# First row's preparation beside the setup without a barrier, and the next row's box sums and raw inputs moved in the order

## The diff under test

The setup becomes pieces that stand in the engines' orders of row 0, with semaphores of their own in place of one count and a barrier. On SP the small inputs, row 0's boxes, context and tokens now come ahead of the weights. The weights land in `kT` and `vv`, the small tables in `qhl`, no longer in `feat`. ACT splits the high halves between the passes of row 0's preparation, DVE the low ones, and DVE makes `kron` with three wide operations in place of 48 narrow ones. The product of `bv` and `wo` moves on PE behind row 0's keys. For every later row, SP issues the boxes and then the context ahead of the loads of units 6 and 7, POOL sums the boxes ahead of the context's split, and `FIRST` goes from 31 to 32. `turn_pool`, `abs_act`, `log_act`, `turn_act`, `clip_dve` and `round_dve` hold the steps that stood in the `prepare_` functions, unchanged; `scales_dve` makes `qscal` and `sep_w`, `bias_rows_dve` the rows of `bg`.

```diff
             LOWS = (2, 3, 5, 6, 8, 10, 12, 14)
-            FIRST, PACE = 31, 8
+            FIRST, PACE = 32, 8
...
+            WEIGHTS = ("wk", "wq", "wv", "wo")
+            homes = (kT[:, :, :, :].rearrange("p w a k -> p (w a k)").bitcast(F32), vv[:, :, :].rearrange("p t n -> p (t n)"))
+            w32 = {n: homes[i // 2][:, i % 2 * 2048:(i % 2 + 1) * 2048] for i, n in enumerate(WEIGHTS)}
+            spare = qhl[:, :, :, :, :].rearrange("p a q w x -> p (a q w x)").bitcast(F32)
+            rel_w, fold, bgb = (spare[:, i * H0:(i + 1) * H0] for i in range(3))
...
+            def small_sp():
+                for dst, name in ((box_lo, "box_lo"), (box_hi, "box_hi"), (sep_w[:, :], "sep_w"), (rel_w, "rel_w"), (fold, "fold")):
+                    sp.dma_start(dst, o(name)).then_inc(s["small_in"], 16)
+                sp.dma_start(bgb, o("bg").partition_broadcast(P)).then_inc(s["small_in"], 16)
+
+            def weights_sp():
+                for n in WEIGHTS:
                     rows = o(n + "T").rearrange("(c p) n -> p c n", p=P)
-                    sp.dma_start(w32[n].rearrange("p (c n) -> p c n", c=rows.shape[1]), rows).then_inc(s["w_in"], 16)
-                sp.dma_start(sep_w[:, :], o("sep_w")).then_inc(s["w_in"], 16)
-                sp.dma_start(rel_w, o("rel_w")).then_inc(s["w_in"], 16)
-                sp.dma_start(fold, o("fold")).then_inc(s["w_in"], 16)
-                sp.dma_start(bgb, o("bg").partition_broadcast(P)).then_inc(s["w_in"], 16)
-                sp.dma_start(box_lo, o("box_lo")).then_inc(s["w_in"], 16)
-                sp.dma_start(box_hi, o("box_hi")).then_inc(s["w_in"], 16)
-                sp.dma_start(bo_g[:, :], o("bo").partition_broadcast(P)).then_inc(s["w_in"], 16)
-
...
+            def bias_rows_sp():
+                sp.wait_ge(s["cleared"], 1)
+                sp.dma_start(sepA_dram[3, 2:8].rearrange("r h k -> (r h) k"), zeros[0:96, :]).then_inc(s["bias_in"], 16)
+                sp.dma_start(sepB_dram[3, 2:8], zeros[0:6, :]).then_inc(s["bias_in"], 16)
+                sp.wait_ge(s["rows"], 1)
+                sp.dma_start(sepB_dram[3, 0:2], ones16[0:2, :]).then_inc(s["bias_in"], 16)
+                for w, q in product(range(2), range(QB)):
+                    sp.dma_start(sepA_dram[3, w:w + 1, :, q * P:(q + 1) * P], bg_hl[0:1, w, :, :]).then_inc(s["bias_in"], 16)
+
...
+            def split_act(n):
+                act.wait_ge(s[n + "_in"], 16)
+                act.activation(next(halves(n)), w32[n], ACT.Copy, scale=RAISE[n]).then_inc(s["split_hi"])
+
+            def split_dve(n):
+                high, low = halves(n)
+                dve.wait_ge(s["split_hi"], WEIGHTS.index(n) + 1)
+                dve.scalar_tensor_tensor(low, w32[n], RAISE[n], high, ALU.mult, ALU.subtract).then_inc(s["split"])
+
+            def clear_pool():
+                pool.memset(zeros, 0.0)
                 pool.memset(sepB[:, :, :], 0.0).then_inc(s["cleared"])
 
-            def setup_dve():
-                step = Chain(s["setup"])
+            setup = Chain(s["setup"])
+
...
+            def kron_dve():
+                setup.after(dve.tensor_scalar(rel_w, rel_w, WSCALE, None, ALU.mult))
+                dve.wait_ge(s["setup"], setup.n)
+                setup.after(dve.tensor_tensor(kron_w, fold.unsqueeze(1).to_broadcast([P, H0, QT]),
+                                              rel_w.unsqueeze(2).to_broadcast([P, H0, QT]), ALU.mult))
+                dve.wait_ge(s["setup"], setup.n)
+                setup.after(dve.tensor_copy(kron[:, 0, :, :], kron_w))
+                dve.wait_ge(s["setup"], setup.n)
+                dve.tensor_tensor(kron[:, 1, :, :], kron_w, kron[:, 0, :, :], ALU.subtract).then_inc(s["kron"])
+
...
-                sp.dma_start(cin, o("ctxT")[n].rearrange("c p s -> p c s")).then_inc(s["raw_in"], 16)
                 for i in range(4):
-                    sp.dma_start(raw[2 + i], o("boxT")[n, (0, 2, 1, 3)[i]].partition_broadcast(P)).then_inc(s["raw_in"], 16)
+                    sp.dma_start(raw[2 + i], o("boxT")[n, (0, 2, 1, 3)[i]].partition_broadcast(P)).then_inc(s["box_in"], 16)
                 for ax in range(2):
                     for i in range(2):
                         sp.dma_start(raw[6 + i][64 * ax:64 * ax + 64, :],
-                                     o("boxT")[n, 2 * i + ax].partition_broadcast(64)).then_inc(s["raw_in"], 16)
+                                     o("boxT")[n, 2 * i + ax].partition_broadcast(64)).then_inc(s["box_in"], 16)
+                sp.dma_start(cin, o("ctxT")[n].rearrange("c p s -> p c s")).then_inc(s["ctx_in"], 16)
 
             def beside_sp(n):
                 if n + 1 < B:
                     tokens_sp(n + 1)
                 for m in range(EARLY, 8):
                     unit_sp(n, m)
-                for m in range(EARLY, 8):
+                for m in (4, 5):
                     load_sp(n, m)
                 if n + 1 < B:
                     raw_sp(n + 1)
+                for m in (6, 7):
+                    load_sp(n, m)
                 if n:
                     sp.wait_ge(s["x1_out"], 16 * n)
                 sp.dma_start(xres[:, :, :], o("x")[n].rearrange("(q p) d -> p q d", p=P)).then_inc(s["xres_in"], 16)
 
+            def sums_pool(n):
+                pool.wait_ge(s["box_in"], 128 * (n + 1))
+                if n:
+                    pool.wait_ge(s["sep_out"], 64 * n)
+                for ax in range(2):
+                    pool.tensor_tensor(rb[:, ax, :], raw[2 + 2 * ax], raw[3 + 2 * ax], ALU.add).then_inc(s["rb"])
+                pool.tensor_tensor(raw[6], raw[7], raw[6], ALU.subtract).then_inc(s["size"])
+
+            def context_pool(n):
+                pool.wait_ge(s["ctx_in"], 16 * (n + 1))
+                if n:
+                    pool.wait_ge(s["v_mm"], 8 * n)
+                pool.tensor_copy(chl[:, 0, :, :], cin).then_inc(s["chi"])
+                pool.wait_ge(s["chi"], n + 1)
+                pool.tensor_tensor(chl[:, 1, :, :], cin, chl[:, 0, :, :], ALU.subtract).then_inc(s["clo"])
+
...
             def prepare_pool(n, t):
-                if t == FIRST - 2 and n < B:
-                    pool.wait_ge(s["raw_in"], 144 * (n + 1))
-                    if n:
-                        pool.wait_ge(s["v_mm"], 8 * n)
-                    pool.tensor_copy(chl[:, 0, :, :], cin).then_inc(s["chi"])
-                    pool.wait_ge(s["chi"], n + 1)
-                    pool.tensor_tensor(chl[:, 1, :, :], cin, chl[:, 0, :, :], ALU.subtract).then_inc(s["clo"])
-                if t == FIRST - 1 and n < B:
-                    if n:
-                        pool.wait_ge(s["sep_out"], 64 * n)
-                    for ax in range(2):
-                        pool.tensor_tensor(rb[:, ax, :], raw[2 + 2 * ax], raw[3 + 2 * ax], ALU.add).then_inc(s["rb"])
-                    pool.tensor_tensor(raw[6], raw[7], raw[6], ALU.subtract).then_inc(s["size"])
+                if n < B:
+                    if t == FIRST - 2:
+                        sums_pool(n)
+                    if t == FIRST - 1:
+                        context_pool(n)
+                    p, step = (t - FIRST) // PACE, (t - FIRST) % PACE
+                    if t >= FIRST and step == 6 and p < 4:
+                        turn_pool(n, p)
...
             def query_act(n, i):
                 act.wait_ge(s["q_mm"], PAIRS * n + i + 1)
+                if n == 0 and i == 0:
+                    act.wait_ge(s["kron"], 1)
+                    act.wait_ge(s["bias_in"], 176)
...
             def attention_act():
-                for t in range(TILES):
-                    prepare_act(0, t)
+                act.wait_ge(s["qscal"], 1)
+                for p in range(4):
+                    for i in range(2):
+                        abs_act(0, p, i)
+                    if p:
+                        split_act(WEIGHTS[p - 1])
+                    log_act(0, p)
+                    for f in range(2):
+                        turn_act(0, p, f)
+                split_act("wo")
                 for n in range(B):
                     between_act(n)
                     batch_act(n)
 
             def attention_dve():
-                for t in range(TILES):
-                    tokens_dve(0, t)
-                    prepare_dve(0, t)
+                scales_dve()
+                for i in range(2):
+                    clip_dve(0, 0, i)
+                for p in range(4):
+                    round_dve(0, p, 0)
+                    if p < 3:
+                        for i in range(2):
+                            clip_dve(0, p + 1, i)
+                    round_dve(0, p, 1)
+                    if p == 0:
+                        for t in range(NTILE * 2):
+                            tokens_dve(0, t)
+                    if p == 1:
+                        split_dve("wk")
+                        kron_dve()
+                    if p == 2:
+                        split_dve("wq")
+                        bias_rows_dve()
+                split_dve("wv")
```

(164 more changed lines are left out.)

42 lines of the change are left out of this document (19 added, 23 removed).

## The computation

```python
def _L0_xattn_ref(queries, keys, values, boxes, Wq, bq, Wk, bk, Wv, bv, Wo, bo, Wg, bg):
    # H = 16 heads, D_K = 64, queries (8, 512, 256), boxes (8, 512, 4)
    # pos: log of clipped |centre difference| / size, and log of size ratios, for each pair of tokens
    emb = box_relational_embedding(boxes)      # sin and cos of 100 * pos * two frequencies
    g = jax.nn.relu(jnp.einsum('bnmd,hd->bhnm', emb, Wg) + bg[None, :, None, None])
    q = (queries @ Wq.T + bq).reshape(b, nq, H, D_K).transpose(0, 2, 1, 3)
    k = (keys @ Wk.T + bk).reshape(b, nk, H, D_K).transpose(0, 2, 1, 3)
    v = (values @ Wv.T + bv).reshape(b, nk, H, D_V).transpose(0, 2, 1, 3)
    a = jnp.einsum('bhqd,bhkd->bhqk', q, k) / jnp.sqrt(jnp.float32(D_K))
    mn = jax.nn.softmax(jnp.log(jnp.clip(g, 1e-06, None)) + a, axis=-1)
    out = jnp.einsum('bhqk,bhkd->bqhd', mn, v).reshape(b, nq, H * D_V)
    return out @ Wo.T + bo

x = x + jnp.tanh(g_xattn[0]) * _L0_xattn_ref(_layernorm(x), ctx_1024, ctx_1024, fside_BxSx4_0, ...)
x = x + jnp.tanh(g_ffn[0]) * _L0_ffn_ref(_layernorm(x), ...)        # attention and mixture of experts
x = x + jnp.tanh(g_xattn[1]) * _L1_xattn_ref(_layernorm(x), ctx_1024, ctx_1024, ...)
x = x + jnp.tanh(g_ffn[1]) * _L1_ffn_ref(_layernorm(x), ...)        # five spiking steps
```

## The kernel as it stood

| what | value |
|---|---|
| median of 3 runs (range) | 3135.71 us (3135.18 to 3141.86) |
| the profiled execution's own time | 3138.28 us |
| span in the profile | 3136.5 us |
| busy: PE, DVE, ACT, POOL | 2624.6 (84%), 2258.4 (72%), 1509.2 (48%), 846.7 us (27%) |
| mean granted clock of TensorE | 0.929 |
| POOL idle before L354, until the raw inputs were in | 239.3 us in 8 times |

### One profiled run, no edit

The page is one execution under the profiler, slowest core; times in us unless marked ns, Lnnn a source line. Parts: engine busy times, 40 slices in busy tenths (PEclk is TensorE's granted clock), DMA queues, the critical chain, the costliest instruction groups (busy, mean ns, idle before and its releaser), DMA issues. The chain is left out here.

```text
span 3136.5 us, 60190 instructions
## 1 busy us (share of the span) xinstructions
PE 2624.6 (84%) x23772; PEld 1550.9 (49%) x23772; DVE 2258.4 (72%) x5843; ACT 1509.2 (48%) x2444; POOL 846.7 (27%) x591
## 2 busy tenths in 40 slices
PE   0488997997998998899798899979997848988886
PEld 0144544554554554454454454546665634554554
DVE  4787887877877878778787788755665434688776
ACT  1565764765765766666576576424331012222221
POOL 1533343243333333433333324200000312111100
PEclk6699998998999999999999999989886888999998
DMA  3243144054055055044124314314001651021100
GB/s 93 78 115 78 44 133 102 8 156 115 2 149 129 2 135 142 2 124 113 42 78 122 79 38 133 75 55 169 28 21 57 229 174 47 15 74 41 41 7 20
DMA packets 154230, 256.00 MB, mean 82 GB/s; under 512 B 26687, under 2 KB 99032, under 8 KB 145368
## 3 DMA queue, kind: packets, MB, share of 16 engines
q1 hardware_dynamic: 150878, 243.77, 28.0%
q0 software_dynamic: 3072, 8.39, 0.8%
HBM read 156.34 MB, written 95.79 MB: 80 GB/s over the span
## 5 line engine op out<-in xcount | busy, mean ns | idle before, releaser
L894 ACT ACTIVATE eb<-bank,small 128x512 f32<-128x512 f32 x512 | 352.8, 689 | 557.7 <-DVE junk L947 555.0
L820 PE MATMUL bank<-kT,qbd 128*32 128x512 f16 x6144 | 432.6, 387 | 61.7 <-ACT eb L894 61.5
L947 DVE TENSOR_SCALAR_CACHE_REDUCE junk<-bank 128x512 f16<-128x512 f32 x512 | 350.7, 685 | 166.8 <-PE bank L820 152.5
L840 PE MATMUL bank<-feat,kron 128*128 128x512 f16 x1536 | 425.4, 387 | 0.0
L956 DVE SCALAR_TENSOR_TENSOR pb<-bank,eb 128x512 f32<-128x512 f32 x512 | 350.5, 685 | 11.2 <-issue 9.7
L852 PE MATMUL bank<-ident,pb 128*128 128x128 f32 x2048 | 320.1, 280 | 18.1 <-DVE pb L961 17.8
L961 DVE TENSOR_SCALAR pb<-pb,small 128x512 f32<-128x512 f32 x512 | 321.9, 629 | 18.0
L852 PEld LDWEIGHTS bank<-ident,pb 128*128 128x128 f32 x2048 | 256.9, 144 | 140.2 <-DVE pb L961 61.1
L906 ACT ACTIVATE ptT<-bank 128x512 f32<-128x512 f32 x512 | 305.1, 596 | 5.7 <-PE bank L852 5.4
L862 PE MATMUL bank<-ptT,vv 128*64 128x64 f32 x8192 | 277.9, 229 | 0.7 <-ACT ptT L906 0.7
L838 PE MATMUL bank<-sepB,sepA 128*128 128x512 f16 x512 | 202.0, 394 | 86.3 <-DVE pb L956 84.3
(11 more groups left out here) (294 smaller groups left out, 4353.4 us busy)
## 6 DMA issues: line engine op xcount, KB each, us to landing
feat_scratch<-stage SPq DMA_DIRECT2D x64, 1024.0 KB, 6.4
feat<-feat_scratch SPq DMA_DIRECT2D x64, 1024.0 KB, 10.7
stage<-in_boxT SPq DMA_DIRECT2D x32, 256.0 KB, 16.3
w1e<-in_w1T SPq DMA_DIRECT2D x8, 1024.0 KB, 6.5
w2e<-in_w SPq DMA_DIRECT2D x8, 1024.0 KB, 10.2
stage<-in_ctxT SPq DMA_DIRECT2D x8, 512.0 KB, 21.8
stage<-in_boxT SPq DMA_DIRECT2D x32, 128.0 KB, 14.4
xin<-in_x SPq DMA_DIRECT2D x8, 512.0 KB, 11.3
```

The lines of the kernel that those rows point to most:

```text
L820: last = pe.matmul(Sb[t % 2][32 * i:32 * i + 32, :], qbd[:, g, x, i, j, :], kT[:, y, 4 * g + i, :], start=(x == y), stop=(x == 1))
L840: last = pe.matmul(G, kron[:, x, HT * g:HT * (g + 1), :].rearrange("p h i -> p (h i)"), feat[:, q % SLOTS, j, y, :], start=False, stop=(x ...
L894: act.activation(eb[:, t % 2, :], Sb[t % 2][:, :], ACT.Exp, bias=small[:, t % 2, 3:4], scale=LOWER).then_inc(s["exp"])
L947: dve.tensor_scalar(junk[:, t % 2, :], Sb[t % 2][:, :], -LOWER, None, ALU.mult, ALU.min, accum_out=small[:, t % 2, 3:4]).then_inc(s["top"])
```

## Measured

New time over old: 0.9741, so faster.

The changed kernel takes 3057.66 us (median of 4 runs, 3052.12 to 3060.23) against 3137.66 us of the kernel before in runs beside it: ratio 0.9741, 95% interval 0.9723 to 0.9759. It is 80 us faster. The forecast was 3029 us with a range of 3008 to 3055, a gain of 107 us: the sign was right, the forecast gain a third larger than the measured one, and the time is just outside the range.

What follows compares the result with a forecast made beforehand. Bound by a serial chain ahead of row 0 and, inside rows, a nearly full PE except while ACT waits for POOL's box sums. Rows 70 + start 37 = 107 us; 3136 - 107 = 3029 us, range 3008 to 3055.

Steps and rivals of the forecast that it cites:

- ACT's step one tile later: In each later row's preparation: ACT needs the box sums one tile later, which helps the stall go whole; no cost was booked.
- the rows' gain: Seven rows that prepare a next one: 8.8 to 10.1 us each, 60 to 75 us in all, put at 70.
- The stall: ACT at the first Abs (L391) waiting for POOL's box sums: 70.5 us in seven preparations, 10.1 each, to go whole.
- PE's clock after a stall: In the seven rows: PE's clock is down after each stall, so the gain is a little more than the stall.
- The start: Row 0: inputs at about 25 us instead of 71.8, some 15 us of setup inside DVE's chain; net 30 to 42 us.
- POOL slowing DVE: In the seven rows: POOL's work now slows DVE, making the gain a little less; no separate size given.

## Looking back

### Why the prediction was right in sign and wrong in size

**Main cause.** Two things made the kernel 80 us faster. The first scores run 50.5 us sooner (107.58 instead of 158.07 us), because the boxes of row 0 are in at 16 us and not behind the setup and its barrier at 72. And seven times, once a row, a stall of about 10 us is gone in which ACT waited for GpSimd's box sums and held up every engine. But the same edit began the preparation one tile later, and that took back nearly half of what the stall had given. With the tile number put back to 31, the kernel takes 3027.11 us instead of 3057.66; the traces place 18.5 us of this in the seven rows. The forecast had been 3029, but that kernel comes near it by luck too: its start is worth 50 us where 37 had been put, and its rows 55 where 70 had been put.

**The step that failed: "ACT's step one tile later" was taken as slack.** The prediction booked the shift only as time for the sums to arrive, and took the rows' gain as the whole stall, 60 to 75 us. The stall did go whole, and tiles 32 to 35 became 69 us shorter by it in seven rows. But tiles 36 to 63 took 3.8 us more and the passage to the next row 0.8 us more, in each of seven rows: 32 us. The rows' term was 36.5 us where 70 had been put. That the shift does this is shown from both sides. The old kernel with nothing but the later start loses 33 us in the same two stretches, and takes 3152.13 us against 3139.26, slower although its stall had shrunk from 70.5 to 51.1 us. The changed kernel with the start at 31 gets 26 us of the 32 back there.

**Why one tile matters.** Every fourth tile PE has 2.08 us of value matmuls (L915). A pass of the preparation has one logarithm on ACT, with a table load ahead of it and another ahead of the next exponential. ACT and those matmuls in the changed kernel, second pass of a row:

```profile
484.91 2.09 PE L915 MATMUL bank<-ptT,vv 128*64 128x64 f32 x64
...
490.09 1.28 ACT L412 ACT_TABLE_LOAD   x1
491.39 1.06 ACT L412 ACTIVATE stage<-stage 128x1024 f32<-128x1024 f32 x1
492.46 1.28 ACT L947 ACT_TABLE_LOAD   x1
493.76 0.69 ACT L947 ACTIVATE eb<-bank,small 128x512 f32<-128x512 f32 x1
...
494.53 0.69 DVE L1009 SCALAR_TENSOR_TENSOR pb<-bank,eb 128x512 f32<-128x512 f32 x1 [1.58 <-issue]
```

and in the changed kernel with the start at tile 31:

```profile
483.76 2.08 PE L915 MATMUL bank<-ptT,vv 128*64 128x64 f32 x64
...
485.25 1.28 ACT L412 ACT_TABLE_LOAD   x1
486.54 1.06 ACT L412 ACTIVATE stage<-stage 128x1024 f32<-128x1024 f32 x1
...
487.62 1.28 ACT L947 ACT_TABLE_LOAD   x1
...
488.91 0.69 ACT L947 ACTIVATE eb<-bank,small 128x512 f32<-128x512 f32 x1
...
489.69 0.69 DVE L1009 SCALAR_TENSOR_TENSOR pb<-bank,eb 128x512 f32<-128x512 f32 x1 [0.16 <-issue]
```

In both, ACT is away from the tiles for 3.7 us. With the start at 31 this begins 1.5 us behind the value matmuls' start, so that it overlaps a stretch in which PE delays the next scores anyway, and DVE waits 0.16 us. In the changed kernel it begins 5.2 us behind them, when there is nothing to hide it, and DVE stands 1.58 us. The wait is put down to "issue", but DVE starts 0.1 us after the exponential of 493.76 has ended. The trace has this in all 28 passes (four in each of seven rows): the logarithm's table load starts 5.2 us behind the value matmuls' start in the changed kernel (once 6.2), and 0.7 to 1.5 with the start at 31, and the 28 waits behind it are 48.4 of the 57.2 us. With the start at 31 all such waits come to 9.7 us. That it is the place of the front half (absolute values, clips, logarithm) was tried by moving only that half back to 31: 3020.23 us, the waits at 11.2. Moving only the back half gave 3082.64 us: the frequencies then followed in the same tile as the logarithm, and ACT was away for 4.8 us and more. That the overlap with the value matmuls is the reason is read from these lines and was not tried by itself. Something else that comes round every four tiles would show the same, such as ACT's copy of the finished outputs (L971), which stands right ahead of the logarithm's load in the changed kernel (489.70 us) and behind the logarithm with the start at 31 (489.98).

The Trainium skill ("ScalarE: Activation LUTs", section "What ACT_TABLE_LOAD costs") gives 1283 ns for a table load and a drain of about 1380 ns beside it. This trace agrees with the first, 1.28 us, and shows no drain of that length: the load at 490.09 follows an operation that ended at 490.08, and the logarithm starts 0.02 us behind the load.

**The stall: right, but the later tile was not needed for it.** The prediction counted on three changes: two loads and the context behind the boxes, the sums ahead of the context's copy, and the later tile. Over the seven rows the wait was 70.5 us before; 51.1 with the start one tile later; 19.7 with the sums and boxes ahead of the context as well; and 0 with two loads behind the boxes. The two changes of order suffice: with them and the start at 31 the wait is zero too, with the sums ready 4.9 to 7.5 us before ACT comes to them. From the first load to the landing of the boxes it became 13.0 us shorter (35.2 to 22.2), as forecast (12 to 15).

**PE's clock after a stall: nothing to be seen in the time.** The prediction gave the rows a little more than the stall for it. The granted clock did rise, in tiles 32 to 35 from a mean of 0.79 of full speed to 0.98. But these tiles became 9.8 us shorter, not more than the 10.1 us for which ACT had stood.

**The start: too cautious.** The forecast was a gain of 30 to 42 us, from boxes that land at 25 us and some 15 us of setup inside the chain. They landed at 16, and the chain from there to the first scores became only 5.2 us longer. The old kernel with only the rows' part took 3106.55 us, so the setup part is worth 49 us. This error hid part of the other: with 50 in place of 37, the sum would have been 3016.

**What the prediction said of POOL slowing DVE.** It is there and small. In row 0 DVE and POOL wait for each other: the split of `wv` begins while POOL is at work and takes 4.43 us, and where the split of `wk` begins 0.15 us ahead of POOL it takes 2.28 us, as alone in the old kernel, and POOL's operation takes 4.33 instead of some 2.4. So each time the one that began second was held for about the rest of the first. In the rows DVE's normalisation took 330.2 us in all against 321.9 before; the growth lies in tiles 0 to 31 of the rows, whose length did not change (98.8 us). With the start back at 31, tiles 36 to 63 stay 0.7 us above the old kernel (82.75 against 82.01); what that is was not found, and the normalisation takes no more time there than before. The Trainium skill ("GPSIMD Engine Reference", section "1. Specifications") says that GpSimd shares its SBUF interfaces with VectorE, and that VectorE instructions with two SBUF inputs contend; the split has two, and the trace agrees by these durations.

### What to carry to other kernels

A long operation that is put between the tiles of a pipeline has a place in the pipeline's own cycle, and moving it by one tile can cost more than the part of a wait that it removes: in the old kernel 33 us in seven rows for 19 us of the stall. Before an offset is changed, list which tiles carry the periodic extra work of the other engines, and put the step that occupies one engine longest, table loads included, where another is already late. And when a change removes a wait and shifts a schedule, time the two separately: here the shift was not needed, and taking it out made the kernel 30 us faster.

### What was not expected of the hardware

That many waits of one kind can carry the label "issue": all 45 waits of up to 2.5 us before the product ended with an exponential that stood behind a table load on ACT. A group's idle time going from 11.2 to 57.7 us, with unchanged work, was the best clue in the whole profile. The second is that two adjacent tiles are enough to hide or show 3.7 us of ACT: the product's wait was 0.16 us in one place and 1.58 us in the other.
